# Absolute sums of w2 on GpSimd as a running sum, with one closing pass on ScalarE

**Profiler page.** The page is one execution under the profiler, slowest core; times in us unless marked ns, Lnnn a source line. Parts: engine busy times, 40 slices in busy tenths (PEclk is TensorE's granted clock), DMA queues, the critical chain, the costliest instruction groups (busy, mean ns, idle before and its releaser), DMA issues.

```text
span 337.1 us, 6159 instructions; the slowest of 8 cores (331.4 to 337.1 us)
## 1 busy us (share of the span) xinstructions
PE 286.4 (85%) x2251; PEld 126.5 (38%) x2258; DVE 266.4 (79%) x415; ACT 250.2 (74%) x460; POOL 84.8 (25%) x140
## 2 busy tenths in 40 slices
PE   4698899999988988988999979999929996495985
PEld 4287555332332332332332333433302542142642
DVE  4671789789899879888988866899991388999791
ACT  3376465789979889889989955678836799998352
POOL 6756100110013224210000013420540059062210
PEclk9999999999999999999999987999996999698799
DMA  3996572561002242345413401000000000000001
GB/s 105 151 174 180 183 156 53 132 158 55 14 16 88 79 135 87 86 134 148 137 41 126 146 6 33 1 4 0 4 0 2 0 1 0 2 0 0 32 33 62
DMA packets 14998, 23.31 MB, mean 69 GB/s; under 512 B 3352, under 2 KB 10360, under 8 KB 14584
## 3 DMA queue, kind: packets, MB, share of 16 engines
q0 software_dynamic: 3728, 14.94, 17.2%
q1 hardware_dynamic: 11240, 7.97, 8.8%
HBM read 19.50 MB, written 3.34 MB: 68 GB/s over the span
## 4 chain that ended last, share of the span: by engine, by line
PE 43%; DVE 22%; ACT 14%; issue 11%; DMA 5%; POOL 4%; ACTq 0%; SPq 0%; DVEq 0%; POOLq 0%
PE banks L1109 14%; PE banks L1077 13%; ACT probs L854 6%; DVE unit_max L696 5%; PE banks L949 4%; DMA attn<-in_W,idx 3%; PE banks L1093 3%; PE banks L992 2%; DVE work L1502 2%; DVE f_ymx L1508 2%; PE banks L1588 2%; DVE work L1494 2%; DVE w2q L749 2%; PE banks L1580 1%; PE banks L1119 1%
## 5 line engine op out<-in xcount | busy, mean ns | idle before, releaser
L696 DVE TENSOR_REDUCE unit_max<-banks 128x1 f32<-128x1024 f32 x128 | 150.0, 1218 | 13.2 <-PE banks L1077 12.7
L854 ACT ACTIVATE probs<-banks 128x512 f32<-128x512 f32 x256 | 137.7, 602 | 29.8 <-PE banks L1093 28.2
L1109 PE MATMUL banks<-probs,v 128*32 128x256 f32 x1024 | 84.2, 402 | 8.9 <-ACT o L860 8.8
L1093 PE MATMUL banks<-q,k 50*128 50x512 f16 x256 | 80.4, 393 | 12.4 <-DVE attn L719 5.9
L1077 PE MATMUL banks<-k,q 48*128 48x512 f16 x256 | 78.4, 385 | 1.0 <-DVE unit_max L696 0.7
L1109 PEld LDWEIGHTS banks<-probs,v 128*32 128x32 f32 x1024 | 21.0, 109 | 56.7 <-ACT probs L854 33.4
L581 POOL TENSOR_SCALAR work<-work,w_scale 128x1024 f32<-128x1024 f32 x16 | 17.8, 1116 | 69.7 <-PE banks L1093 69.7
L1077 PEld LDWEIGHTS banks<-k,q 48*128 48x128 f16 x256 | 14.5, 94 | 44.8 <-issue 24.8
L1093 PEld LDWEIGHTS banks<-q,k 50*128 50x128 f16 x256 | 17.9, 93 | 28.6 <-ACT probs L854 14.4
L1347 PE MATMUL banks<-w1q,xq_t 128*128 128x512 bf16 x62 | 16.3, 416 | 5.1 <-ACT xq_t L1361 5.0
L949 PE MATMUL banks<-x_own_t,wq_sb 128*128 128x128 f32 x128 | 17.8, 282 | 0.0
(11 more groups left out here) (181 smaller groups left out, 410.0 us busy)
## 6 DMA issues: line engine op xcount, KB each, us to landing
work<-in_w1t POOLq DMA_DIRECT2D x8, 512.0 KB, 6.0
work<-in_w2t POOLq DMA_DIRECT2D x8, 512.0 KB, 4.9
q_dram<-w2q SPq DMA_DIRECT2D x24, 64.0 KB
q<-q_dram SPq DMA_DIRECT2D x14, 96.0 KB
k<-k_dram SPq DMA_DIRECT2D x4, 288.0 KB, 6.3
wo_sb<-in_wo POOLq DMA_DIRECT2D x1, 1024.0 KB, 7.8
b_sb<-in_b POOLq DMA_DIRECT2D x1, 1024.0 KB, 5.9
ln_g_sb<-in_ln_g POOLq DMA_DIRECT2D x1, 1024.0 KB, 8.3
```

Of the source, the lines that this page charges most:

```text
L696: dve.tensor_reduce(unit_max[:, s % 2, c:c + 1], banks[:, bank:bank + 2, :], AXY, ALU.max).then_inc(S.s1_read, 1)
L854: act.activation(probs[:, k % SLOTS, x], score_bank(use_at["item", k, x]), ACT.Exp).then_inc(S.exp, 1)
L1093: pe.matmul(score_bank(use), k6[rows, g, kt * P:(kt + 1) * P], q6[rows, half, g * TILE_HEADS:(g + 1) * TILE_HEADS, :], start=True, stop=Tr ...
L1109: last = pe.matmul(banks[j * VW:(j + 1) * VW, PV_BANK, 0:HQ], v[:, kt, g, :], probs[:, k % SLOTS, x, jt, :], start=(kt == 0), stop=(kt == ...
```

**Old kernel.**

| what | value |
|---|---|
| time, median of 3 runs | 342.36 us (337.37 to 343.8) |
| span of the profiled execution, slowest core (core 2) | 337.1 us |
| spans of the 8 cores | 331.4 to 337.1 us |
| TensorE busy | 286.4 us (85%) |
| VectorE busy | 266.4 us (79%) |
| ScalarE busy | 250.2 us (74%) |
| GpSimd busy | 84.8 us (25%) |
| 180 to 192 us, of 12 us: TensorE, VectorE, ScalarE, GpSimd busy | 11.25, 10.29, 10.71, 0.53 us |

**Reference program.**

```python
def weight_quant(w):
    scale = 1.0 / jnp.clip(jnp.mean(jnp.abs(w)), 1e-05)
    q = jnp.clip(jnp.round(w * scale), -1.0, 1.0) / scale
    return w + jax.lax.stop_gradient(q - w)

def bitlinear158(x, w, b):
    xq = act_quant(rms_norm(x))
    wq = weight_quant(w)
    return jnp.einsum('bsd,od->bso', xq, wq) + b

h = W_eff[x]                       # (4, 1024, 512)
h = h + attention(layernorm(h))    # 32 query heads, 8 key heads of 16
# feed-forward: w1 is (2048, 512), w2 is (512, 2048)
h = h + bitlinear158(layer_norm(gelu(silu(bitlinear158(norm(h), w1, b1)))), w2, b2)
```

**Modification.** The eight absolute sums of w1 stay on ScalarE. Those of w2 move to GpSimd, which keeps one running sum of 128x1024: for each piece it computes 2 max(x, 0), adds the sum so far, and subtracts x, since |x| = 2 max(x, 0) - x. The first piece needs no addition. At tick 89 ScalarE waits for the eighth piece and reduces the running sum with one pass, so `total` for w2 has one column instead of eight. The two buffers lie in memory that was junk space (`abs_acc` in that of ScalarE's sums for w1, `abs_one` in `M.start`). The helper `link` counts an instruction's end on a semaphore and waits for it.

```diff
+        abs_acc = M.junk[0][:].bitcast(F32)
+        abs_one = M.start[:].bitcast(F32)
+        abs_cols = (W_CHUNKS, 1)
...
@@ GpSimd, in the loop over ticks k, after the issue of the later loads
+                for w, c in weights_at(k, ABS_STEPS):
+                    if w == 1:
+                        piece = W1_ORDER[c]
+                        pool.wait_ge(S.ffn_w[w][piece], 16)
+                        pool.wait_ge(S.s2, 2 * k)
+                        if c == 0:
+                            pool.wait_ge(S.abs, W_CHUNKS)
+                        else:
+                            pool.wait_ge(S.abs_acc, c)
+                        link(pool.tensor_scalar(abs_one, chunk[piece], 0.0, 2.0, ALU.max, ALU.mult))
+                        if c > 0:
+                            link(pool.tensor_tensor(abs_one, abs_acc, abs_one, ALU.add))
+                        sums = pool.tensor_tensor(abs_acc, abs_one, chunk[piece], ALU.subtract)
+                        sums.then_inc(S.abs_acc, 1)
@@ ScalarE, at the end of tick k
                 for w, c in weights_at(k, ABS_STEPS):
-                    piece = W1_ORDER[c]
-                    act.wait_ge(S.ffn_w[w][piece], 16)
-                    if w + c:
-                        act.wait_ge(S.abs, w * W_CHUNKS + c)
-                    act.activation(abs_junk, chunk[piece], ACT.Abs, accum_out=abs_part[:, w, c:c + 1]).then_inc(S.abs, 1)
+                    if w == 0:
+                        piece = W1_ORDER[c]
+                        act.wait_ge(S.ffn_w[w][piece], 16)
+                        if c:
+                            act.wait_ge(S.abs, c)
+                        act.activation(abs_junk, chunk[piece], ACT.Abs, accum_out=abs_part[:, w, c:c + 1]).then_inc(S.abs, 1)
+                if k == ABS_STEPS[1][-1] + 2:
+                    act.wait_ge(S.abs_acc, W_CHUNKS)
+                    act.activation(abs_acc, abs_acc, ACT.Copy, accum_out=abs_part[:, 1, 0:1]).then_inc(S.abs, 1)
@@ TensorE, the total over the partitions
-                pe.wait_ge(S.abs, W_CHUNKS * (w + 1))
+                pe.wait_ge(S.abs, sum(abs_cols[:w + 1]))
                 free_bank(use_at["mean", w])
-                pe.matmul(mean_bank(w), ones[:], abs_part[:, w], start=True, stop=True).then_inc(S.abs_tot, 1)
+                pe.matmul(mean_bank(w), ones[:], abs_part[:, w, 0:abs_cols[w]], start=True, stop=True).then_inc(S.abs_tot, 1)
```

More of the change, by code:

```diff
@@ L232, in attention_semaphores @@
     S.abs = sem("abs_sums_ready")
+    S.abs_acc = sem("w2_abs_accumulated")
     S.abs_tot = sem("abs_totals_in_psum")
@@ L367, in mean_bank @@
         def mean_bank(w):
-            return banks[:, S2_BANKS[use_at["mean", w] % len(S2_BANKS)], 0:W_CHUNKS]
+            return banks[:, S2_BANKS[use_at["mean", w] % len(S2_BANKS)], 0:abs_cols[w]]
         def turn_bank(s):
```

**Forecast.** GpSimd's running sum was to bound the kernel: its closing pass ends at 201.5 us against 194.35 us, about +7 us, with the 3 us gained earlier vanishing in that wait. Forecast 349.5 us, range 343 to 357 us.

**Effect.** Slower: a run takes 8.0% more time than it did.

The kernel takes 367.72 us after the change (median of 4 runs, 365.28 to 375.11), against 340.39 us for the kernel before on the same chip (4 runs, 337.37 to 343.8). The ratio is 1.080, with a 95% interval of 1.0712 to 1.0888: slower by some 27 us, where 7 us were forecast. In the run of 375.11 us some cores ran at a lower granted clock, and the ratio leaves it out. The profiled execution after has a span of 363.5 us on its slowest core, core 6; the other cores lie between 360.4 and 363.2 us. Every core lost, from 24.3 to 30.0 us against its own span before. TensorE is busy for 286.4 us, exactly as before; GpSimd is busy for 148.7 us instead of 84.8 us.

What follows compares the result with a forecast made beforehand.

Steps and rivals of the forecast that it cites:

- The main cause: At tick 89 ScalarE waits in order for GpSimd's sum, holding up TensorE and VectorE: 201.5 - 194.35 = about +7 us.
- the first pass: GpSimd's 2 max(x, 0) over 128x1024 for each piece of w2, priced as a tensor_scalar at 1.12 us.
- the two-input passes: GpSimd's addition and subtraction for the pieces of w2, tensor_tensor over 1024 elements, about 2.56 us each.
- The gain on ScalarE: Attention, about 150 to 195 us: removing eight sums, 10.1 us, shortens it by only some 3 us, lost in the wait.
- The step after the wait: The stretch after the total keeps its form and gives nothing back.

**Why the prediction was wrong.**

**The main cause, which the prediction named and sized wrongly.** The prediction said that GpSimd would not keep up with its running sum, and that ScalarE, standing at tick 89 in its own order, would hold up TensorE and VectorE until the sum was complete. That is what happened: ScalarE waited 25.4 us for GpSimd's last pass on the slowest core and 21.6 to 25.4 us over all eight, and its next copy came 25.4 us later than before, of 26.4 us between the two profiled spans. With ScalarE's sums put back and GpSimd's passes running beside them for nobody, the kernel took 345.75 us and not 367.72 us: 22.0 us hang on the wait.

**The term that was mis-sized: the first pass.** The prediction priced 2 max(x, 0) at 1.12 us, from the kernel's own rounding, a GpSimd tensor_scalar of the same shape and type. It takes 3.63 us. The rounding is a pair of mult and add, the new pass a pair of max and mult, and GpSimd does not run them at the same speed. Eight passes took 29.1 us, not 9.0 us. This error of 20.1 us is more than the whole delay of the chain, which ended at 218.7 us and not near 200 us; the two-input passes came out 3.2 us shorter than priced. The run that changed only the pair to mult and add shows it: the pass fell to 1.05 us and the kernel to 348.6 us, 19.1 us less. The Trainium skill's page "GPSIMD Engine Reference", section "4.1 Engine selection", has one-input operations on GpSimd at roughly line rate. The traces agree for mult and add (1.05 us for 1024 elements), and not for max and mult (3.63 us) or for one operation alone (2.80 us); there the measurement decides.

**That this run came close to the predicted 349.5 us is in part luck.** ScalarE waited only 2.4 to 5.0 us in it, for a kernel 8.5 us slower than before. The rest came from two things that the prediction had at nothing: ScalarE reached its closing pass later, after a stretch in which VectorE was held up and the clock fell for a while, and the segment after the wait ran longer at the lower clock. The forecast was also laid on a median of 342.4 us for the kernel before, which with a fourth run is 340.4 us.

**The two-input passes, nearly right.** Doubling the undisturbed tensor_tensor over 512 elements gave 2.56 us for 1024; they took 2.35 us, fifteen of them 35.2 us instead of 38.4 us. The same page, section "3.1 Elementwise — side-by-side cycle accounting", gives a two-input operation about 2.6 cycles per element against 1.03 for bodies of at most two operations, a ratio of 2.5; the traces' ratio, 2.35 to 1.05 us, is 2.2 and agrees roughly, but a body of one multiplication took 2.80 us.

**The gain on ScalarE, 3 us forecast, not there.** The prediction expected some 3 us from taking eight sums off ScalarE, and expected the wait to swallow them. After the change ScalarE reached its closing pass at 194.3 us on average over the cores, and before it began the copy that comes next at 194.4 us: nothing was gained to be swallowed. Nor does the kernel show a gain without the wait. With seven of the eight pieces left out altogether, ScalarE did one closing pass for eight sums and never waited, and the kernel took 341.6 us against 340.1 us (ratio 1.0042, 0.9997 to 1.0087). On the slowest core one segment ran in 10.5 us instead of 11.9 us; then the score matmuls ran into the maxima's round trip through DRAM, 3.80 us for the store and 3.66 us for the load in the chain of waits, and gave it back. Five of the eight cores kept a gain of 0.4 to 1.4 us over three segments, the other three lost 1.3 to 4.7 us, and the slowest core counts.

**A cost that the prediction left out.** It took the engines around the wait as undisturbed. GpSimd's long passes hold up small VectorE instructions: the ones that prepare the maxima, 0.17 us before, took up to 2.2 us after the change when they began during a pass. In the run with the passes beside ScalarE's sums four such hold-ups cost 4.2 to 5.4 us on each core, and the kernel was 5.6 us slower than before, while the later loads shifted alone left it unchanged (340.65 against 340.01 us). That the hold-ups make up most of the 5.6 us is read from the trace, and a lower granted clock on four of the cores has a part; no run took the hold-ups away with GpSimd as full. The Trainium skill's page "SBUF — State Buffer", section "SBUF: two separate sides", says that VectorE and GpSimd share a pair of ports, and that the pair goes to one of them as an exclusive lock for the whole of an instruction. The trace agrees: a held VectorE instruction ended with GpSimd's pass (204.07 against 204.04 us), and the maxima, which read PSUM, kept their 1.22 us.

**The step after the wait, wrong by some 3 us on most cores.** The prediction let everything behind the sum run as before. On the slowest core of each profile that looks right, 143.7 us from the copy at tick 90 to the end against 142.8 us. But on the other seven cores this stretch took 138.1 to 139.8 us before, and after the change it took 141.6 to 143.7 us on all eight, 3.4 us more on average. All of it lies in the first segment. TensorE's clock was granted at half (1.2 of 2.4 GHz) when it started again at 220 us, after 26.9 us without work. Before, five of the eight cores went through that segment at 2.4 GHz in 13.6 us; on the other three, core 2 among them (at half from 200 to 206 us, after two idle gaps), it took 15.1 to 16.6 us; after the change it took 16.8 to 18.7 us. That the clock makes the whole difference is not shown by a run of its own.

**What to carry to other kernels.**

A row prices another instruction only if the operations are the same, not just engine, shape and type: on GpSimd a tensor_scalar over the same elements cost 1.05 or 3.65 us depending on its pair. Work moved to an idle engine must be timed as a chain against the moment at which an in-order engine asks for it: here 68.6 us from GpSimd's first pass to its last stood against some 43 us until tick 89, and the whole surplus became a stop of three engines, which came out of it at half clock. An engine that looks idle is not free either, since its long passes hold up a neighbour's shortest instructions, and these can sit on the path.

**What the runs showed of the hardware that was not expected.**

- GpSimd's tensor_scalar, 128x1024 float32: mult and add 1.05 us, add and mult 1.06 us; one operation alone, mult or max, 2.80 us; max and mult, mult and max, mult and min, 3.63 to 3.67 us. A single multiplication thus takes 2.7 times as long as a multiplication with an addition of zero.
- GpSimd's tensor_tensor over the same shape took 2.36 us with two buffers as inputs and 1.89 us when both inputs were the same buffer.
- A VectorE instruction of 8 elements per partition took 1.90 us instead of 0.17 us when it began during a GpSimd tensor_tensor, while VectorE's reductions from PSUM beside the same passes were unchanged (1.22 us).
